# Earlier table fill, keys' and values' weight products in the DeltaNet preparation, reordered last routing block

### What does this kernel compute?

```python
def step(S, inp):                      # layer 1, scanned over time
    q_t, k_t, v_t, a_t, b_t, g_t = inp
    Sk = jnp.einsum('bij,bj->bi', S, k_t)
    S_new = a * (S - b * (Sk[:, :, None] * k_t[:, None, :])) + b * (v_t[:, :, None] * k_t[:, None, :])
    o = jnp.einsum('bi,bij->bj', q_t, S_new) * g_t
...
logits = xt @ Wr + br                  # layer 2, top 1 of 8 experts
gate, idx = jnp.max(probs, axis=-1), jnp.argmax(probs, axis=-1)
h1 = jnp.maximum(jnp.einsum('th,ehf->etf', xt, W1) + b1[:, None, :], 0.0)
ye = jnp.einsum('etf,efh->eth', h1, W2) + b2[:, None, :]
...
sim = (q k^T) * SCALE                  # layer 3, cross attention with Wq, Wk, Wv, Wout
sim = (sim - mean) * 1.5 + mean
out = softmax(sim) @ v @ Wout + bout
...
token_probs, probs_idx = jax.lax.top_k(probs, 2)      # layer 4, top 2 of 8 experts
out = (gelu(x wg + wgb) * (x w1 + w1b)) w2 + w2b, times the gate
```

### Which lines change?

The wait and the nine transfers that fill the first table move from SyncE's stream of block B to the end of its stream in block A, behind waits for the loads of x, of the projection weights and of the attention weights. Units 0 to 7 of `KeyValues` move from block D to block B, two per chunk, all through PSUM bank 7, each waiting for the eviction of the one before; their buffers are placed earlier, and `ST` and `STg` now share the memory of `KTb` and `kbTb`. In the routing, the update of the running count is split off from `place` (`count`), the moments of chunk 2 are computed in block C, those of chunk 3 earlier in block D, and the order of units, routing matmuls and evictions in block D is new.

```diff
--- before.py
+++ after.py
@@ -138,7 +138,6 @@
         self.wqT = sb("kv_wqT", [P, HEADS, P])
         self.wout = sb("kv_wout", [P, HEADS, P])
 
-    def place_products(self, sb):
         self.wkT = sb("kv_wkT", [P, HEADS, CTX])
         self.wvT = sb("kv_wvT", [P, HEADS, CTX])
         self.wqk = sb("kv_wqk", [CTX, HEADS * P])
@@ -158,13 +157,13 @@
         dve.tensor_scalar(self.cS[:, :], self.cT[:, :], MATRIX_SCALE, self.csum[:, :], ALU.mult, ALU.add).then_inc(self.s_spread, 1)
 
     def room(self, u):
-        return self.bank[1 + u % self.DEPTH]
+        return self.bank[7] if u < self.PRODUCTS else self.bank[1 + u % self.DEPTH]
 
     def tensor(self, pe, lo, hi):
         for u in range(lo, hi):
             dst = self.room(u)
-            if u >= self.DEPTH:
-                pe.wait_ge(self.s_out, u - self.DEPTH + 1)
+            if u:
+                pe.wait_ge(self.s_out, u if u <= self.PRODUCTS else max(u - self.DEPTH + 1, self.PRODUCTS))
             if u < self.TURNS:
                 if u == 0:
                     pe.wait_ge(self.s_w, 16 * 5)
@@ -342,7 +341,7 @@
     def place(self, dve, r):
         lo, hi = ROUNDS[r]
         n = hi - lo
-        within, total = self.places(r)[1:]
+        within = self.places(r)[1]
         base, one = self.base[:, lo:hi, :], self.one[:, lo:hi, :]
         dve.wait_ge(self.s_rank, r + 1)
         self.chain.run(dve, dve.tensor_tensor(base, within.rearrange("p (a n) -> p a n", n=E), mid_col(self.cum[:, :], n), ALU.add))
@@ -350,8 +349,10 @@
         self.chain.run(dve, dve.tensor_tensor(base, base, one, ALU.mult))
         self.chain.run(dve, dve.tensor_reduce(self.pos[:, lo:hi], base, AX.X, ALU.add))
         dve.tensor_copy(self.plan_i[:, lo:hi], self.pos[:, lo:hi]).then_inc(self.s_plan, 1)
+
+    def count(self, dve, r):
         dve.wait_ge(self.s_tot, r + 1)
-        dve.tensor_tensor(self.cum[:, :], self.cum[:, :], total, ALU.add).then_inc(self.s_cum, 1)
+        dve.tensor_tensor(self.cum[:, :], self.cum[:, :], self.total, ALU.add).then_inc(self.s_cum, 1)
         dve.wait_ge(self.s_cum, r + 1)
 
     def send(self, pool, r, slots):
@@ -495,6 +496,11 @@
                 sp.dma_start(br0[:, :], a["br0"].partition_broadcast(P)).then_inc(s_w0, 16)
                 sp.dma_start(wr1[:, :], a["wr1"]).then_inc(s_w0, 16)
                 keyvals.sync(sp)
+                sp.wait_ge(s_fillz, 2)
+                sp.wait_ge(s_x1, 16)
+                sp.wait_ge(s_wp, 64)
+                sp.wait_ge(keyvals.s_w, 16 * 5)
+                fill_rows(sp, fills[0])
 
             @block.gpsimd
             def _(pool):
@@ -691,11 +697,6 @@
                 def kv(g, c):
                     return kvqg[:, 4 * g:4 * g + 4, c, :]
 
-                @block.sync
-                def _(sp):
-                    sp.wait_ge(s_fillz, 2)
-                    fill_rows(sp, fills[0])
-
                 @block.vector
                 def _(dve):
                     for g in range(CHUNKS):
@@ -786,6 +787,7 @@
                             pe.wait_ge(a_lt, g)
                         pe.matmul(bank[5][:, :], C[:, LOW_STRICT, :], grp(rla, g).rearrange("p a n -> p (a n)"),
                                   start=True, stop=True).then_inc(q_lt, 1)
+                        keyvals.tensor(pe, 2 * g, 2 * g + 1)
                         pe.wait_ge(d_kb, 2 * g + 2)
                         pe.wait_ge(p_el, 2 * g + 2)
                         for i, src in enumerate((kv(g, 0), grp(kb, g), kv(g, 2), grp(gQ, g), kv(g, 3))):
@@ -804,9 +806,12 @@
                         for b in range(SEQS):
                             last = pe.matmul(bank[6][:, b * P:(b + 1) * P], KTb[:, b, :], kbTb[:, b, :], start=True, stop=True)
                         last.then_inc(q_at, 1)
+                        keyvals.tensor(pe, 2 * g + 1, 2 * g + 2)
                     for g in range(CHUNKS):
                         pe.wait_ge(d_r0, g + 1)
                         pe.wait_ge(a_lt, CHUNKS)
+                        if g == 0:
+                            pe.wait_ge(keyvals.s_out, keyvals.PRODUCTS)
                         if g >= 2:
                             pe.wait_ge(a_t0, g - 1)
                         turned(bank[7 - g % 2 * 2], RB, g).then_inc(q_t0, 1)
@@ -853,8 +858,10 @@
                         act.activation(KTb[:, :, :], quad(bank[0][:, :]), ACT.Copy).then_inc(a_ev, 1)
                         act.wait_ge(q_tr, 5 * g + 2)
                         act.activation(kbTb[:, :, :], quad(bank[1][:, :]), ACT.Copy).then_inc(a_ev, 1)
+                        keyvals.scalar(act, 2 * g, 2 * g + 1)
                         act.wait_ge(q_tr, 5 * g + 4)
                         act.activation(grp(gQT, g), quad(bank[3][:, :]), ACT.Copy).then_inc(a_ev, 1)
+                        keyvals.scalar(act, 2 * g + 1, 2 * g + 2)
                     for g in range(CHUNKS):
                         act.wait_ge(q_t0, g + 1)
                         act.activation(grp(TB, g), quad(bank[7 - g % 2 * 2][:, 0:4 * H]), ACT.Copy).then_inc(a_t0, 1)
@@ -877,8 +884,7 @@
 
             nZT, U, UT, M = AT, AM, XL, TI
             S = [s2(f"S{i}", [P, 4, P]) for i in range(2)]
-            ST = s2("ST", [P, 4, P])
-            STg = s2("STg", [P, 4, P])
+            ST, STg = KTb, kbTb
             c_zt = sem("c_zt")
             c_nzt = sem("c_nzt")
             c_u = sem("c_u")
@@ -1059,8 +1065,10 @@
                             dev_end(1)
                             rounds.gates(dve, 0)
                             rounds.place(dve, 0)
+                            rounds.count(dve, 0)
                         dve.wait_ge(c_o, g + 1)
                         dve.tensor_tensor(grp(GO, g), quad(bank[4][:, :]), grp(gateT, g), ALU.mult).then_inc(c_oe, 1)
+                    rounds.moments(dve, 2)
                     g = CHUNKS - 1
                     dve.wait_ge(c_out, CHUNKS)
                     dve.tensor_tensor(grp(X, g), grp(X, g), quad(bank[5][:, :]), ALU.add).then_inc(c_x, 1)
@@ -1081,7 +1089,6 @@
             ew = s3("g_ew", [1, NW, E - 1])
             ef = s3("g_ef", [1, NW])
             words = s3("g_words", [1, NW // PACK])
-            keyvals.place_products(s3)
 
             def table(dve):
 
@@ -1107,51 +1114,50 @@
                 @block.vector
                 def _(dve):
                     rounds.choose(dve, 1)
-                    rounds.moments(dve, 2)
+                    rounds.moments(dve, 3)
                     rounds.gates(dve, 1)
                     rounds.place(dve, 1)
-                    rounds.moments(dve, 3)
                     rounds.seeds(dve, 2)
                     for _ in range(3):
                         rounds.step(dve, 2)
                     rounds.shifts(dve, 2)
                     rounds.normalize_dve(dve, 3)
+                    rounds.count(dve, 1)
                     rounds.choose(dve, 2)
                     rounds.gates(dve, 2)
                     rounds.place(dve, 2)
+                    rounds.count(dve, 2)
                     table(dve)
                     keyvals.vector(dve)
 
                 @block.tensor
                 def _(pe):
+                    k = keyvals.PRODUCTS
                     rounds.router(pe, 1, 1)
-                    keyvals.tensor(pe, 0, 4)
+                    keyvals.tensor(pe, k, k + 3)
                     rounds.rank(pe, 1)
-                    keyvals.tensor(pe, 4, 10)
+                    keyvals.tensor(pe, k + 3, k + 7)
                     pe.wait_ge(rounds.s_row, 3)
                     rounds.turn(pe, 2)
-                    keyvals.tensor(pe, 10, 11)
                     pe.wait_ge(rounds.s_rowd, 1)
                     rounds.turn(pe, 3)
                     rounds.router(pe, 2, 2)
-                    keyvals.tensor(pe, 11, 12)
                     rounds.router(pe, 2, 3)
-                    keyvals.tensor(pe, 12, 14)
+                    keyvals.tensor(pe, k + 7, k + 9)
                     rounds.rank(pe, 2)
-                    keyvals.tensor(pe, 14, keyvals.UNITS)
+                    keyvals.tensor(pe, k + 9, keyvals.UNITS)
 
                 @block.scalar
                 def _(act):
+                    k = keyvals.PRODUCTS
                     rounds.exps(act, 1)
-                    keyvals.scalar(act, 0, 9)
+                    keyvals.scalar(act, k, k + 6)
                     rounds.normalize_act(act, 2, 2)
-                    keyvals.scalar(act, 9, 10)
                     rounds.turned(act, 2)
-                    keyvals.scalar(act, 10, 11)
                     rounds.turned(act, 3)
-                    keyvals.scalar(act, 11, 12)
+                    keyvals.scalar(act, k + 6, k + 8)
                     rounds.exps(act, 2)
-                    keyvals.scalar(act, 12, keyvals.UNITS)
+                    keyvals.scalar(act, k + 8, keyvals.UNITS)
 
                 @block.gpsimd
                 def _(pool):
```

### Where does the old version spend its time?

How to read it: one execution, slowest core, us unless ns; L and a number is a source line. 1 busy time by engine, 2 the same in 40 slices (tenths; PEclk the granted TensorE clock), 3 DMA queues, 4 the chain that set the end, 5 groups by cost and what they waited for, 6 DMA issues and landing times.

```text
span 695.0 us, 16715 instructions
## 1 busy us (share of the span) xinstructions
PE 608.0 (87%) x5008; PEld 511.6 (74%) x5008; DVE 424.1 (61%) x1575; ACT 337.8 (49%) x890; POOL 177.9 (26%) x256
## 2 busy tenths in 40 slices
PE   3967599989969919999999999999999989999990
PEld 2546599987469906777787777778777779989990
DVE  6489625564336627966767676766667756634443
ACT  1653245334424405565555555555555546555650
POOL 0045564103426510000202010110202033634441
PEclk9979889997989969999999999999999999999996
DMA  7169900015056569991000000000000455587735
GB/s 238 34 123 200 195 6 3 1 25 160 32 164 192 145 151 203 197 243 4 17 0 15 0 11 4 4 12 0 15 0 16 142 157 178 160 267 240 233 116 183
DMA packets 81761, 71.01 MB, mean 102 GB/s; under 512 B 18396, under 2 KB 63457, under 8 KB 81440
## 3 DMA queue, kind: packets, MB, share of 16 engines
q1 hardware_dynamic: 78176, 63.85, 38.4%
q0 software_dynamic: 3520, 6.35, 2.7%
HBM read 43.75 MB, written 27.34 MB: 102 GB/s over the span
## 4 chain that ended last, share of the span: by engine, by line
PE 50%; DVE 5%; issue 3%; DMA 3%; ACT 2%; POOL 1%; SPq 0%; ACTq 0%; DVEq 0%; POOLq 0%
PE bank L1813 16%; PE bank L1775 15%; PE bank L1833 7%; PE bank L1379 6%; PE bank L1411 3%; DMA e_back<-byrow 1%; POOL byrow L1536 1%; ACT e_hg L1446 1%; DVE X L2079 1%; DVE t_nmx L1933 1%; DMA t_back<-byrow 1%; DVE e_hT L1486 1%; DMA e_W<-in_w1b 0%; PE bank L1374 0%; DVE st L108 0%
## 5 line engine op out<-in xcount | busy, mean ns | idle before, releaser
L1813 PEld LDWEIGHTS bank<-wide,t_PT 128*128 128x128 f32 x1024 | 131.7, 192 | 53.8 <-issue 46.7
L1813 PE MATMUL bank<-wide,t_PT 128*128 128x128 f32 x1024 | 136.8, 277 | 2.7 <-DVE X L2079 2.4
L1907 ACT ACTIVATE t_PT<-bank 128x512 f32<-128x512 f32 x128 | 76.4, 597 | 125.9 <-PE bank L1833 125.9
L1775 PE MATMUL bank<-wide,t_xq 128*128 128x512 f32 x256 | 132.6, 601 | 0.8 <-POOL t_xq L1719 0.8
L1933 DVE TENSOR_REDUCE t_nmx<-bank 128x1 f32<-128x512 f32 x128 | 88.2, 689 | 51.4 <-PE bank L1775 47.3
L1876 ACT ACTIVATE t_Pr<-bank,t_nmx 128x512 f32<-128x512 f32 x128 | 87.2, 681 | 4.5 <-DVE t_nmx L1933 4.5
L1536 POOL DMA_INDIRECT byrow<-e_y,e_dst x62 | 60.5, 976 | 87.3 <-ACT e_y L1458 63.0
L1833 PE MATMUL bank<-C,t_Pr 128*128 128x128 f32 x512 | 77.0, 273 | 0.5 <-ACT t_Pr L1876 0.5
L1486 DVE SCALAR_TENSOR_TENSOR e_hT<-bank,c,e_hg 128x128 f32<-128x128 f32 x156 | 44.0, 345 | 53.1 <-PE bank L1411 34.6
L1734 POOL DMA_INDIRECT slots<-t_rows,plan_i x28 | 27.1, 968 | 169.4 <-DVE plan_i L2061 163.0
L1379 PE MATMUL bank<-e_xT,e_W 128*128 128x128 f32 x496 | 69.3, 279 | 1.1 <-DMA e_W<-in_w1a 1.1
(11 more groups left out here) (304 smaller groups left out, 936.7 us busy)
## 6 DMA issues: line engine op xcount, KB each, us to landing
slots<-fill SPq DMA_DIRECT2D x17, 1040.0 KB, 16.8
e_WG<-in_wgb SPq DMA_DIRECT2D x39, 256.0 KB
e_W<-in_w1b SPq DMA_DIRECT2D x39, 256.0 KB
e_W<-in_w1a SPq DMA_DIRECT2D x23, 256.0 KB
e_xs<-slots SPq DMA_DIRECT2D x62, 65.0 KB
w2a<-in_w2a SPq DMA_DIRECT2D x1, 2048.0 KB, 9.1
u<-in_w2b SPq DMA_DIRECT2D x1, 2048.0 KB, 11.6
e_back<-byrow SPq DMA_DIRECT2D x4, 512.0 KB
```

The source lines that it names most:

```text
L1775: pe.matmul(BS[u % 4][:, :], xq[u // HEADS][:, :], Kq[:, hd, :], start=True, stop=True).then_inc(s_s, 1)
L1813: last = pe.matmul(BO[:, 0:D], PT[u % 2][:, t * P:(t + 1) * P], VW[:, u % HEADS, t, :], start=(t == 0), stop=(t == KT_N - 1))
L1907: act.activation(PT[u % 2][:, :], BT[u % 2][:, :], ACT.Copy).then_inc(s_pt, 1)
```

### What were the times without the change?

| what | value |
|---|---|
| time, median of 3 runs (lowest to highest) | 695.55 us (692.04 to 697.14) |
| profiled execution: time / span | 697.11 us / 695.0 us |
| mean granted TensorE clock, share of full speed | 0.943 |
| TensorE matmul busy | 608.0 us (87%) |
| VectorE busy | 424.1 us (61%) |
| ScalarE busy | 337.8 us (49%) |
| GpSimd busy | 177.9 us (26%) |
| DMA, mean over the span | 102 GB/s |

### Faster or slower?

Run time went up by 2.2%.

The changed kernel took 710.37 us (median of 4 runs, 706.17 to 715.11), the kernel before 695.84 us (median of 4, 692.04 to 697.14). The ratio is 1.022, with a 95% interval of 1.0134 to 1.0306: slower by about 14.5 us. The profiled execution of the changed kernel took 706.17 us with a span of 704.1 us, the fastest of its four runs; the profiled one of the kernel before took 697.11 us, near the slowest of its own four.

A forecast was written before the change was run, and what follows sets the result against it. The prediction placed the change in the first 193 us, blocks where all engines go on together, with SyncE's issue in block A on the path. It summed +18.3 + 1.5 - 5 = +14.8 us to 710 us, 8 chances in 10 for 701 to 716.

The forecast's parts named there:

- SyncE waits at the end of block A for the others, so they must wait for SyncE too: End of block A: read as a meeting of all engines, so the others cannot begin block B before SyncE arrives.
- 21.5 us plus 38.5 us of issue, so +18.3 us: Block A: fill starts about 21.5 us, issue ends at 60.0 instead of block end at 41.8, about +18.3 us on path.
- earlier landing of the fill gives nothing, since its readers start after 154 us: Fill of the first table: landing sooner saves no time, its readers starting after 154 us; issue in block B counted hidden.
- the eight units cost block B 1.5 us on the path: Block B: takes up the eight units; four products of the last two chunks were counted as 1.5 us on the path.
- the last plan comes 5 us earlier: Block D: moments and products leave the chains before the last plan, written at 178.61 us; estimated to come 5 us earlier.
- sum of 14.8 us: Whole kernel: +18.3 for block A, +1.5 for block B, -5 for block D, giving +14.8 us, about 710 us.
- strongest way to the other side: End of block A: SyncE's issue does not hold back other engines; only block D's gain less block B's cost, about 692 us.

### Why was the prediction right, and where it was right by luck?

The main cause of the slower time is the end of block A: all engines wait there until SyncE has issued the last of its transfers, and SyncE issues the nine transfers of the fill only about as fast as the table is written (1,040 KB at the 205 GB/s measured there would take 5.1 us, an estimate; from the third on an issue took 4.6 to 5.9 us). With the fill in block A, SyncE was busy from 22.08 to 60.35 us, VectorE and ScalarE sat idle for 21 us and more, and block B started 18.96 us later. With the fill alone moved to block A, and nothing else of the change, the kernel took 715.11 us against 698.31 us before; with the fill alone put back into block B, the rest of the change kept, it took 698.45 us, the time of the kernel before. With four, seven and nine of the transfers in block A, block B started at 40.7, 54.3 and 60.8 us: with four on time, with seven and nine 0.44 us after the last issue in block A.

- The step "SyncE waits at the end of block A for the others, so they must wait for SyncE too" held: the start of block B followed the last issue within 0.45 us with seven and with nine transfers.
- The step "21.5 us plus 38.5 us of issue, so +18.3 us" held in the trace: 22.08 plus 38.27 us, +18.96 us. With the fill alone moved to block A, the nine issues took 42.33 us.
- The step "earlier landing of the fill gives nothing, since its readers start after 154 us" failed. The prediction looked only at those who read the table, and had the fill in block B as hidden. The inverse by levels in block B became 7.4 us shorter (34.18 to 26.74 us). In the kernel before, the last rows of the table were still being written when the levels began; TensorE paused for 3.50 us in the middle of equal matmuls, and then ran at a low granted clock (0.65 in the second level). With the fill done before the levels there was no such pause in any of six traces, whether the products were in block B or not; with the fill running into them there was one in both. On one and the same chip, with the products in block B, the levels took 34.25 us with the fill running into them and 27.15 us without.
- That the pause is a late load of instructions is my reading. In the kernel before, the first 16 KB packet of the instruction queue behind the start of the levels moved 8.3 us after it, within the pause; with the whole fill put back into block B of the changed kernel 6.5 us after it, again within the pause (4.9 us); in the six other traces 1.5 to 3.3 us after it. Compared with the traces that have the products in the same block, it came 5.0 us later both times. In both pauses TensorE went on 1.3 to 1.8 us after that packet had ended. The Trainium skill (Runtime: NRT & Kernel Launch, section Instruction fetch mechanics) states that an engine's sequencer fetches its next block of instructions by a DMA queue of its own and that the cost is mostly hidden; the trace agrees in that it shows a queue of instruction packets beside the data's, and has a case in which 3.50 us were not hidden. No run tests the link by itself, and why the packet comes late is not shown.
- The step "the eight units cost block B 1.5 us on the path" was neither borne out nor refuted. From the start of block B to its first level it took 36.39 us with the products and 36.08 without, in a pair on one chip 34.65 with and 34.79 without, in a pair on another 36.53 with and 34.78 without: -0.1 to +1.75 us. What the prediction left out is that they give about 1 us back in the first level: without them TensorE waits 3.0 to 3.9 us just before it and starts it at a low clock (64 matmuls in 3.26 to 3.39 us instead of 2.08).
- The step "the last plan comes 5 us earlier" was about right in the profiled execution: 4.4 us earlier counted from the start of block D, and the block 4.3 us shorter. It is no fixed gain, though. One and the same kernel took 40.52 us for this block at a granted clock of 0.70 and 35.81 us at 0.79, and the time with the new order and the products was 0 to 4.4 us better than without them.
- The sum of 14.8 us met the 14.5 us of the medians, but not by its terms: in the profiled executions it is 18.96 + 0.31 - 7.44 in block B and its start, + 0.19 in block C, - 4.32 in block D and + 1.40 after it, or 9.1 us. The unseen 7.4 us make it smaller than the prediction. What made it larger again is the choice of executions: the profiled one of the changed kernel was its fastest, 4.2 us below its median (the others took 707.55, 713.18 and 715.11 us against 706.17), and that of the kernel before 1.3 us above its own. So the near hit of 0.3 us is luck; the mechanism of the loss, SyncE's issue at the end of block A, is not. What the slower executions of the changed kernel lost has not been traced; their mean granted clocks were 0.939, 0.928 and 0.931, against 0.936.
- The strongest way to the other side, no wait for SyncE's issue, did not occur. A kernel with only as many transfers in block A as SyncE can issue in time (four) comes close to that case: 686.94 us against 698.31 us, 1.8% below the kernel before on the one chip, and 686.25 against 693.15 us, 0.9% below, on another.

### What carries over to other kernels?

A transfer that nobody waits for is not free in a block that ends with a meeting of all engines: its issue holds the queue's engine (here a transfer of 1,040 KB, in packets of under 2 KB, took 0.4 us to issue for the first and 4.6 to 6.9 us from the third on where nine or seven were issued in a row; whether size or pieces make it so was not varied). So put into a block only as many as can be issued before the other engines are done, and the rest into the next. Ask also where such a bulk transfer ends: if it still runs when an engine enters a long stretch of instructions, look for idle time of kind "issue" there: with the low clock behind it, that cost 6 to 7 us here. And a gain in a block whose granted clock swings between 0.7 and 0.8 is not read from one profile.

### What did the runs show of the hardware?

- TensorE paused while the last rows of the fill were being written: 3.50 us in the kernel before, 4.9 us in the changed kernel with the fill in block B, in the midst of a run of equal matmuls, and no pause in the six traces where the fill had ended before the levels.
- After the 3.50 us pause TensorE's 61 matmuls took 3.47 us and the next 64 took 3.14 us, where 64 take 2.03 us at full clock (2.4 GHz): the granted clock was 0.65 over the second level.
- TensorE stood idle for 26.5 us before its first matmul of block B in the changed kernel (granted clock 0.51 from 39.8 to 60.8 us, which is about the level of 1.2 GHz), and for 5.8 us in the kernel before; the first part of block B took nearly the same time, 36.39 and 36.08 us. With 19.4 and 5.8 us of such idle time, in two runs on one chip, it took 34.75 and 34.65 us.
- The issue of the same nine transfers took 38.27 and 38.53 us in the changed kernel and the kernel before, and 42.33 and 43.39 us in two kernels run together on one chip.
- Of TensorE's 64 first matmuls of the levels: 3.34 us where it had waited 3.0 us before them, 2.08 us where it had waited 0.5 us.
